# Attention over eight batches on eight cores: other lags for the norms, two-tile projections, scores over heads first

**Trace summary.** One profiled execution on the slowest core, in us unless ns is written; L12 is line 12 of the kernel. 1 busy time (PEld: TensorE's weight loads), 2 busy tenths in 40 slices (PEclk: granted clock), 3 DMA queues, 4 the chain that ended last, 5 costly groups with the idle time before them and its releaser, 6 DMA issues.

```text
span 187.1 us, 3679 instructions; the slowest of 8 cores (181.0 to 187.1 us)
## 1 busy us (share of the span) xinstructions
PE 142.5 (76%) x1374; PEld 67.5 (36%) x1374; DVE 85.4 (46%) x292; ACT 102.8 (55%) x124; POOL 71.9 (38%) x175
## 2 busy tenths in 40 slices
PE   7981559973997595778859998799899948976620
PEld 7951222341432242233424242334436422433310
DVE  6486835772245343746842315143542570352210
ACT  2253726192394943787856343848595967890000
POOL 7787874288076537683851001202022050000000
PEclk9996555699579789999995559669999996996555
DMA  5798003013317323223234000110011020000000
GB/s 81 174 273 240 23 0 65 20 21 64 61 30 72 70 42 63 45 54 77 52 76 81 0 0 0 24 21 0 0 25 25 0 42 4 0 4 0 4 28 18
DMA packets 23433, 8.78 MB, mean 47 GB/s; under 512 B 20141, under 2 KB 22957, under 8 KB 23406
## 3 DMA queue, kind: packets, MB, share of 16 engines
q1 hardware_dynamic: 23118, 8.29, 21.1%
q10 hardware_dynamic: 288, 0.16, 0.6%
HBM read 3.67 MB, written 0.13 MB: 20 GB/s over the span
## 4 chain that ended last, share of the span: by engine, by line
issue 34%; PE 20%; POOL 18%; DVE 12%; ACT 5%; SPq 3%; DMA 3%; POOLq 0%; DVEq 0%; ACTq 0%
PE f_pq L2425 17%; ACT f_e_sb L2406 4%; POOL f_s_q L1750 3%; POOL f_qn L2275 3%; POOL f_s_q L1748 3%; PE f_sc L2425 3%; SPq L1801 2%; POOL f_squ L2300 2%; POOL f_qko L2295 1%; DVE f_qko L1895 1%; DMA f_k_oth<-f_s_k 1%; DMA f_q_oth<-f_s_q 1%; DVE f_stat L1851 1%; POOL f_sqo L2263 1%; DVE f_vo L1897 1%
## 5 line engine op out<-in xcount | busy, mean ns | idle before, releaser
L2406 ACT ACTIVATE f_e_sb<-f_sc 128x1536 f32<-128x1536 f32 (+1 forms) x63 | 87.6, 1440 | 25.1 <-PE f_sc L2425 24.7
L2425 PE MATMUL f_pq<-f_e_sb,f_vo 128*18 128x256 f32 (+3 forms) x560 | 47.0, 453 | 0.7 <-DVE f_hh L2097 0.3
L2425 PE MATMUL f_sc<-f_q_oth,f_k_oth 32*128 32x256 f16 x280 | 23.4, 300 | 13.4 <-ACT f_e_sb L2406 8.4
L2003 DVE RECIPROCAL f_rden<-f_pq 128x20 f32<-128x20 f32 (+1 forms) x20 | 5.5, 274 | 41.6 <-PE f_pq L2425 41.6
L2425 PE MATMUL f_pq<-f_late_s,f_o_t 128*128 128x170 f32 (+3 forms) x80 | 18.2, 359 | 4.6 <-DVE f_o_t L1989 4.5
L2425 PEld LDWEIGHTS f_pq<-f_e_sb,f_vo 128*18 128x18 f32 (+3 forms) x560 | 14.4, 110 | 19.2 <-issue 15.3
L2425 PEld LDWEIGHTS f_pq<-f_late_s,f_o_t 128*128 128x128 f32 x80 | 13.6, 230 | 15.2 <-issue 15.2
L2425 PEld LDWEIGHTS f_sc<-f_q_oth,f_k_oth 32*128 32x128 f16 x280 | 7.6, 95 | 30.9 <-ACT f_e_sb L2406 15.8
L2425 PE MATMUL f_pq<-f_e_sb,f_v 128*9 128x256 f32 (+2 forms) x192 | 16.0, 465 | 2.4 <-DVE f_late_s L2080 0.8
L2295 POOL TENSOR_TENSOR f_qko<-f_qko,f_reso 128x160 f32<-128x160 f32 x7 | 3.7, 522 | 27.3 <-DVE f_reso L2007 27.3
L2425 PE MATMUL f_pq<-f_w_oth,f_xt 128*128 128x250 f32 x24 | 10.3, 519 | 4.7 <-DVE f_q_own L1960 2.0
(11 more groups left out here) (200 smaller groups left out, 184.7 us busy)
## 6 DMA issues: line engine op xcount, KB each, us to landing
f_late_s<-in_late SPq DMA_DIRECT2D x1, 1017.0 KB, 13.0
f_x_sb<-in_x SPq DMA_DIRECT2D x1, 512.0 KB, 12.8
f_xt<-in_x_t SPq DMA_DIRECT2D x1, 512.0 KB, 11.4
f_q_oth<-f_s_q SPq DMA_TRANSPOSE x28, 2.4
f_x_sb<-in_x SPq DMA_DIRECT2D x2, 128.0 KB, 6.7
f_x_sb<-in_x SPq DMA_DIRECT2D x1, 256.0 KB, 10.8
f_xt<-in_x_t SPq DMA_DIRECT2D x1, 256.0 KB, 11.0
f_k_oth<-f_s_k SPq DMA_TRANSPOSE x14, 2.4
```

What stands on the lines that cost most here:

```text
L2003: steps.done(dve.reciprocal(over, wide[:, :, :, w - 1]))
L2406: act.activation(e_sb[:, i % LOTS, 0:n, :], sc[:, bank:bank + n, :], ACT.Exp, scale=1.0 / (Q_SCALE * K_SCALE)).then_inc(exp_done, 1)
L2425: return pe.matmul(out_, l, r, start=start, stop=stop)
```

**Starting point.**

- median of 3 runs: 187.56 us (187.43 to 189.34)
- the profiled execution's own time: 189.98 us
- its span on the core shown (core 4): 187.1 us, other cores 181.0 to 183.2 us
- TensorE busy: 142.5 us (76%)
- ScalarE busy: 102.8 us (55%)
- VectorE busy: 85.4 us (46%)
- GpSimd busy: 71.9 us (38%)
- ScalarE's exponentials waiting for scores: 24.7 us, 13 times
- mean granted TensorE clock, core 4: 0.807

**Reference program.**

```python
xn = layernorm(x)                                  # x: 8 batches x 256 tokens x 128
q = (ln(xn, lna) @ Wq.T + bq) * HD ** -0.25        # 16 heads of 8
k = (ln(xn, lnb) @ Wk.T)      * HD ** -0.25
v =  ln(xn, lnb) @ Wv.T + bv
def step(carry, i):                                # 3 steps of recurrent attention
    qp = qcur @ lq.T + lq_b; kp = k @ lk.T + lk_b; vp = v @ lv.T + lv_b
    sq = ln(qp, lnc) * rsqrt(temp); sk = ln(kp, lnd)       # norms over the 8 columns of a head
    probs = softmax(where(in_window, sq @ sk.T / sqrt(8), -inf))
    iter_out = probs @ vp
    diff = mean(|iter_out - prev|)                 # over all batches: convergence, next window
    qcur += iter_out; prev = iter_out              # unless converged
s = attn_out @ Wo.T + bo
mask = argmax(xn @ m1 @ m2 + mb)                   # picks one of 64 columns in each of 8 blocks
g = silu(relu(xn . w1[mask]) . w2[mask] + b2)
return x + s * g
```

**Change tried.**

- The order of `STEPS` puts (1, 0) before (0, 4).
- One projection task now takes the two tiles of a batch: six tasks in place of twelve, with other places. The gated layer's tasks have other places too.
- In a turn whose value pieces end a unit, TensorE and VectorE take the tasks ahead of the pieces and the copy of their sums.
- Sums, guesses, refining and splits have lags of their own, for base batches and for updates.
- Scores of a set are issued for the first 128 keys of all heads, then for the other 128, in place of head by head.
- Row norms are all refined on VectorE, in three operations in place of five; the square of batch 1 goes to ScalarE and its query split to VectorE; own queries and keys share one tile, and one engine copies both in one instruction, by turns ScalarE and VectorE; some copies before the loop swap engines.
- `a` and `s` are placed in turns of the loop.

The core of the diff:

```diff
-STEPS = [(0, 0), (0, 1), (0, 2), (0, 3), (0, 4), (1, 0), (1, 1), (0, 5), (1, 2), (0, 6), (1, 3), (0, 7),
-         (1, 4), (1, 5), (1, 6), (1, 7), (2, 0)]
+STEPS = [(0, 0), (0, 1), (0, 2), (0, 3), (1, 0), (0, 4), (1, 1), (0, 5), (1, 2), (0, 6), (1, 3), (0, 7), (1, 4), (1, 5), (1, 6), (1, 7), (2, 0)]
...
-PROJECT_AT = {4: 1, 5: 1, 6: 2, 7: 3, 8: 6, 9: 7, 10: 12, 11: 13, 12: 16, 13: 17, 14: 22, 15: 23}
-OWN_AT = {("r", 0): 4, ("x", 0): 28, ("lr", 0): 29, ("lg", 0): 31, ("lg", 1): 34, ("f", 0): 35, ("h", 0): 36,
-          ("f", 1): 38, ("h", 1): 39, ("f", 2): 41, ("h", 2): 42, ("f", 3): 44, ("h", 3): 45, ("rs", 0): 48}
+PROJECT_AT = {2: 1, 3: 2, 4: 13, 5: 19, 6: 26, 7: 28}
+OWN_AT = {('r', 0): 4, ('x', 0): 31, ('lr', 0): 32, ('lg', 0): 34, ('lg', 1): 35, ('f', 0): 37, ('h', 0): 38, ('f', 1): 39, ('h', 1): 40, ('f', 2): 41, ('h', 2): 45, ('f', 3): 46, ('h', 3): 48, ('rs', 0): 51}
...
+def in_front(i):
+
+    return any(UNIT_SET[n] == i for n in range(len(O_UNITS)))
...
-SUMS_AT = {i: [(0, b) for b, at in BASE_AT.items() if at + 1 == i]
-           + [u for u, at in UPDATE_AT.items() if at + 2 == i] for i in range(LOTS_ALL)}
-GUESSES_AT = {i: [(0, b) for b, at in BASE_AT.items() if at + 1 == i]
-              + [u for u, at in UPDATE_AT.items() if at + 1 == i] for i in range(LOTS_ALL)}
-NORMS_AT = {i: [(0, b) for b, at in BASE_AT.items() if at + 3 == i]
-            + [u for u, at in UPDATE_AT.items() if at + 4 == i] for i in range(LOTS_ALL)}
...
+SQUARES_AT, SQUARED = ordered(0, 0)
+BY_VECTOR = [(0, 1)]
+SUMS_AT, SUMMED = ordered(1, 2)
+GUESSES_AT, GUESSED = ordered(1, 2)
+REFINES_AT, REFINED = ordered(2, 3)
+NORMS_AT, NORMED = ordered(3, 5)
...
-                    last = project(i, px[:, 0:OQK + OV], w_oth[:, :])
+                    for q in range(QT):
+                        last = project(QT * i + q, px[:, q * (OQK + OV):(q + 1) * (OQK + OV)], w_oth[:, :])
...
-                    rows = slice(SLOT * (h % 4), SLOT * (h % 4) + SLOT)
-                    for k in range(QT):
+                for k in range(QT):
+                    for j, (s, h) in enumerate(some):
+                        r, b = STEPS[s]
+                        rows = slice(SLOT * (h % 4), SLOT * (h % 4) + SLOT)
                         last = mm(sc[:, at + j, k * T:(k + 1) * T], keys_of(b)[rows, h // 4, k * P:(k + 1) * P],
                                   queries_of(r, b)[rows, h // 4, :])
...
+                if in_front(i):
+                    for task in TASKS_AT[i]:
+                        do(task)
                 for c in PIECES_AT.get(i, []):
                     outputs(c)
-                for task in TASKS_AT[i]:
-                    do(task)
-            for task in TAIL:
-                do(task)
+                if not in_front(i):
+                    for task in TASKS_AT[i]:
+                        do(task)
```

More of the change, by code:

```diff
@@ L165 @@
             + [task for task, at in OWN_AT.items() if at == i] for i in range(LOTS_ALL)}
-TAIL = [("a", 0), ("s", 0)]
-ORDER = [task for i in range(LOTS_ALL) for task in TASKS_AT[i]] + TAIL
+ORDER = [task for i in range(LOTS_ALL) for task in TASKS_AT[i]]
 TASK = {task: n for n, task in enumerate(ORDER)}
+def in_front(i):
+    return any(UNIT_SET[n] == i for n in range(len(O_UNITS)))
 def walk():
@@ L176, in walk @@
         tasks = [("task", task) for task in TASKS_AT[i]]
-        for kind, what in work + tasks:
+        for kind, what in tasks + work if in_front(i) else work + tasks:
             if kind == "task":
@@ L183, in walk @@
                 before[unit] = issued
-    for task in TAIL:
-        banks[task] = (unit + 1) % 2
     return banks, before
@@ L1673, in straight @@
                              "sk_set"))
-        rows_ready, rows_guessed, rows_done = (sem(n) for n in ("rows_ready", "rows_guessed", "rows_done"))
+        first_squared, slots_set = sem("first_squared"), sem("slots_set")
+        rows_ready, rows_guessed = sem("rows_ready"), sem("rows_guessed")
         p_full, qk_evicted, evicted = sem("p_full"), sem("qk_evicted"), sem("evicted")
@@ L1677, in straight @@
             sem(n) for n in ("own_squared", "own_var", "own_guessed", "own_refined", "own_weighted"))
-        own_q_split, own_k_split, own_turned, own_q, own_k = (
-            sem(n) for n in ("own_q_split", "own_k_split", "own_turned", "own_q", "own_k"))
+        own_q_split, own_k_split, own_turned = sem("own_q_split"), sem("own_k_split"), sem("own_turned")
+        own_in = [sem(f"own_in{g}") for g in range(GQ)]
         squared, var_ready, guessed, refined, q_split, k_split = (
@@ L1767, in refine_rows @@
             steps.wait()
-            steps.done(eng.tensor_scalar(t, t, 1.5, None, ALU.add))
-            steps.wait()
-            return eng.tensor_tensor(y, y, t, ALU.mult)
+            return eng.scalar_tensor_tensor(y, t, 1.5, y, ALU.add, ALU.mult)
         @block.sync
@@ L1788, in _ @@
             load_turned(2)
-            sp.dma_start(late_s[:, :], late).then_inc(late_in, 16)
             load_rows(3)
             load_turned(3)
+            sp.dma_start(late_s[:, :], late).then_inc(late_in, 16)
             sp.dma_start(m2_s[:, :], m2).then_inc(m2_in, 16)
@@ L1842, in _ @@
             dve.tensor_scalar(bqs[:, :], col["bq"], QK_SCALE, None, ALU.mult).then_inc(bq_ready, 1)
-            for i in range(2):
-                dve.wait_ge(centred_full, i + 1)
-                dve.tensor_copy(centred[:, i, :], sc[:, (1, 4, 5)[i], 0:D]).then_inc(centred_copied, 1)
+            dve.tensor_copy(id_h[:, :], id_s).then_inc(id_h_ready, 1)
+            steps.done(dve.scalar_tensor_tensor(wk8[:, :], row["lnc_row"], INV_SQRT_E, row["lnd_row"], ALU.mult,
+                                                ALU.mult))
+            steps.wait()
+            dve.tensor_reduce(bound[:, 0:1], wk8[:, :], AX_X, ALU.max, apply_absolute_value=True).then_inc(wk_ready, 1)
             def row_stats(group):
@@ L1861, in row_stats, with refined_rows @@
                    .then_inc(rows_ready, 1)
+            def refined_rows(group):
+                dve.wait_ge(rows_guessed, group + 1)
+                steps.done(refine_rows(steps, group))
+                steps.wait()
             row_stats(0)
[L1864 to L1873, removed]
+            dve.wait_ge(w_full, 1)
+            dve.tensor_copy(w_own[:, 0:WQK], sc[:, 2, 0:WQK]).then_inc(w_copied, 1)
+            refined_rows(0)
             def evict_qk(t):
@@ L1901, in from_all @@
             def from_all(wide):
-                halves, added = (v[:, 0:WQK].rearrange("p (a d) -> p a d", a=2)[:, :, 0:OH * CD] for v in (wide, b_own))
-                values, ends_of = (v[:, WQK:WQK + OV].rearrange("p (h x) -> p h x", x=VW) for v in (wide, b_own))
-                return halves, added, values, ends_of
+                thirds = wide.rearrange("p (a d) -> p a d", a=3)
+                added = b_own[:, 0:WQK].rearrange("p (a d) -> p a d", a=2)[:, :, 0:OH * CD]
+                values, ends_of = (v.rearrange("p (h x) -> p h x", x=VW) for v in (thirds[:, 2, :], b_own[:, WQK:WQK + OV]))
+                return thirds[:, 0:2, 0:OH * CD], added, values, ends_of
             def from_others(wide):
@@ L1936, in refine @@
                 return dve.scalar_tensor_tensor(y, t, low, y, ALU.subtract, ALU.mult)
[L1938 to L1942, removed]
             def split_queries(a, z):
-                for q in range(QT):
-                    heads = slice(4 * a, 4 * z)
+                for g in range(a, z):
+                    heads = slice(4 * g, 4 * g + 4)
                     last = dve.tensor_tensor(
[L1949 to L1952, removed]
+                        qn0[:, g, :, :].rearrange("p q (h c) -> p q h c", c=CD),
+                        qk0[:, 0, :, heads.start * CD:heads.stop * CD].rearrange("p q (h c) -> p q h c", c=CD),
+                        y0[:, 0:QT * H].rearrange("p (q h) -> p q h", q=QT)[:, :, heads].unsqueeze(3)
+                        .to_broadcast([P, QT, 4, CD]), ALU.mult)
                 steps.done(last)
@@ L1959, in copy_own @@
                 dve.wait_ge(own_turned, g + 1)
-                dve.tensor_copy(q_own[:, 0, g, :], pq[:, 0, :].bitcast(F16)[:, 0:T]).then_inc(own_q, 1)
+                dve.tensor_copy(qk_own[:, g, :, :].rearrange("p a t -> p (a t)"), turned(g)).then_inc(own_in[g], 1)
+            evict_qk(0)
+            evict_qk(1)
+            row_stats(1)
+            dve.wait_ge(own_squared, 2)
+            dve.tensor_reduce(var0[:, :], sq0[:, :, :, :].rearrange("p a q (h c) -> p (a q h) c", c=CD), AX_X, ALU.add)\
+               .then_inc(own_var, 1)
+            refined_rows(1)
+            dve.wait_ge(scales_ready, 1)
+            dve.wait_ge(own_guessed, 1)
+            refine(0, var0[:, :], y0[:, :], t0[:, :]).then_inc(own_refined, 1)
+            dve.wait_ge(own_refined, 1)
+            dve.wait_ge(shift_ready, 1)
             split_queries(0, 1)
             split_queries(1, 2)
-            copy_own(0)
+            evict_first(2)
+            evict_first(3)
```

(144 more changed lines are left out.)

127 lines of the change are left out of this document (60 added, 67 removed).

**Predicted.** The prediction took ScalarE's exponentials as the loop's backbone (63 sets at 1.44 us, 87.6 us). Its terms summed as 187.6 - 7 (start) - 7 (scores) + 1 (early own second step) = 174.6 us; it forecast 174.5 us, range 167 to 182.

**After the run.** New time over old: 0.9195, so faster.

The changed kernel takes 174.89 us (median of 4, 172.39 to 179.52) where the kernel before takes 188.45 us (median of 4, 187.43 to 190.12); the ratio of the undisturbed executions is 0.9195, with a 95% interval of 0.903 to 0.936.

What follows compares the result with a forecast made beforehand.

Steps and rivals of the forecast that it cites:

- The shorter block of scores: Score matmuls in the loop: heads first shortens each set's block from 0.33 to about 0.12 us at full clock, saving 7 us.
- The start: First eight exponentials: two-tile tasks, row refining on VectorE and moved work give 2.5 us a set instead of 3.5, saving 7 us.
- The early own second step: Step (1, 0) comes at set 15 instead of 18; its norms, split and transposes may arrive late, costing 1 us.
- The last stretch: End of the kernel, 168.7 to 187.1 us: claimed to stay as it was.

**Why the total was right and half of its reasons were not.**

The forecast was 174.5 us with 167 to 182; measured were 174.89 us. It was the sum of four terms, and two large errors cancelled: 7 us were counted for a step worth nothing, and the main cause, worth at least as much, was left out. That the total came out right was luck. Below, a set is one of the 63 groups of three heads, counted from 0; its time is the start of its exponential, and spans and sets are given for the median of the eight cores of a profiled execution.

**The main cause was not in the sum: guesses issued a turn too early held up ScalarE, and a later lag freed it.** ScalarE makes the first guess of each query norm in the same queue as the exponentials. In the kernel before, the guess for an updated query was issued one turn after the task that feeds it, while VectorE summed the squares two turns after. ScalarE stood for the sum 8 times, 19.0 us in all (core 0), and TensorE stood 11.4 us for a buffer that an exponential had to free. In one such place that was followed in time, with the early lag put back, the scores of the next set had been done for over a microsecond when ScalarE went on, and TensorE, after a stand of 2.79 us, went on at the lower of its two clock levels (six score matmuls took 0.61 us and not 0.40). The change issues guess and sum in the same turn, and the two waits are 3.6 and 2.0 us. With that one lag put back, the changed kernel took 187.24 us (181.8 us by the median span of the cores, against 169.1); with that one lag alone put into the kernel before, the median span fell from 181.7 to 172.9 us, and the medians of its runs from 186.22 to 180.22 us. The prediction had counted only the 24.7 us that the exponentials waited for scores and called the rest "other ScalarE work or waiting"; the wait of the guess for its sum (`f_lnu` for `f_varu`), 19.2 us on the page before, was the second largest of ScalarE, and the diff changes that very lag.

In the Trainium skill the page "PSUM — Partial Sum Buffer", section "Engine vs sequencer instructions", calls ScalarE's queue strict FIFO. By that, one early instruction holds back all behind it, and the trace agrees: with the early lag put back, the exponential starts directly after the two instructions of the late guess, at 113.38 us after 112.91 us.

**The shorter block of scores, 7 us, failed outright.** The step said that the two halves of a head queue on the same rows and that issuing heads first would cut 0.33 us to about 0.12 us at the full clock. The distance from a set's scores to the next product was 0.32 us after the change; with the scores head by head again the kernel took 173.89 us, against 174.89 us. In the head by head order three matmuls, one of each head, were recorded starting together at 33.70 us and the other three at 33.88 to 33.89 us, as with the heads first: the overlap of the heads was there before. The step was right that the two halves of a head follow each other, but they do so in either order, so a block of six is two rounds of three; its 0.12 us for the block at the full clock is what one round takes (starts at 128.76 and 128.88 us in the changed kernel). I had inferred a loss from one distance, 0.33 us, without looking at the starts inside the block.

The Trainium skill's page "TensorE: Matmul & The Clock Gate", section "Part 3: Packing small matmuls — row/col tiling", says that small matmuls in distinct row groups run at the same time. The trace agrees: three starts within 0.02 us. The same section says that matmuls start in program order; here the recorded starts differ from it, and the measurement decides.

**The start, 7 us, held in the main.** The step said that the first eight sets would take 2.5 us each in place of 3.5, and took off 7 us (its own figures give 8). Set 8 came 6.2 us earlier (40.9 against 47.1 us), but 1.8 us of that lay ahead of the first set; the eight sets took 2.9 us each in place of 3.4, 4.4 us less. The two sets after them brought more, so that set 10 came 10.1 us earlier. Two tiles a task are a good part: with one tile a task again set 10 came 5.2 us later and the kernel took 182.47 us. The places of the last eight tiles' row norms matter too, but only in company: put early again, together with a later refining, the changed kernel took 183.85 us; moved later by themselves in the kernel before, they gave nothing that stands out of the spread (186.08 against 188.94 us by the slowest core, but 181.8 against 181.4 us by the median core over all executions).

**The early own second step, 1 us, was right in kind.** The step said that the queries of step (1, 0) might arrive late. They did: TensorE waited for them once, for 4.0 us on every core, up to 54.0 us on core 0. What this cost the whole isn't known: ScalarE's wait for the scores behind it was 1.84 us there, and the gain still grew from 10.1 us at set 10 to 11.5 us at set 18.

**The last stretch was said to stay.** From the start of the last exponential to the end it went from 19.8 to 17.4 us by the medians, though its work is the same. On core 3 the last score matmuls took 0.39 us in both kernels. Before, TensorE then stood 1.44 us for a copy on VectorE, which was still at the decision, and the turn back to tokens behind it took 1.10 us for four matmuls; after, it stood 0.47 us and the same turn took 0.64 us. So an earlier decision, and with it a clock that stayed at its upper level, fit the gain; no run separates them.

**What to carry to other kernels.**

When one engine carries the backbone, list everything in its queue and ask of each small instruction whether its operand is there when its turn comes: nine guesses of some 0.5 us each, issued one turn early, cost about 9 us in the kernel before and 13 us in the changed one. A consumer issued in an earlier turn than its producer has to wait. The same turn isn't always enough: in the changed kernel the guesses for base queries (`f_lno`) are issued in the turn of their sums, and ScalarE still stands 8.0 us for them in 5 waits (core 0). And undo one part at a time even when the total is as forecast, since here a right total hid a step worth nothing and a cause left out.

**What was not expected of the hardware.**

- Score matmuls of 32 rows overlapped across heads with either order in the program: three starts within 0.02 us, the next three 0.18 us later at the half clock and 0.12 us later at the full one. Where two of the three heads had the same 32 rows, the six started as two, two, one and one.
- A stand of TensorE of 2.79 us was followed by the lower clock: six score matmuls 0.61 us and not 0.40 us. Over the same twelve sets (30 to 42) of core 0 the granted clock was 0.80 with the early guesses and 0.94 without. On that core TensorE's stands for a free buffer grew by 11.2 us and the span by 14.6 us; the lower clock may be the rest, but no run separates it.
- Losses grow on their way: 3.6 us lost at set 8, with the row norms of the last tiles early and the refining a turn later, were 10.1 us at set 30 (101.1 against 91.0 us).
